# Stacking the last keys by eight heads, an activation table loaded ahead, and four dummy matmuls in a two-layer block kernel

**Profiler page.** One profiled execution on the slowest core, in us unless ns is written; L12 is line 12 of the kernel. 1 busy time (PEld: TensorE's weight loads), 2 busy tenths in 40 slices (PEclk: granted clock), 3 DMA queues, 4 the chain that ended last, 5 costly groups with the idle time before them and its releaser, 6 DMA issues.

```text
span 205.6 us, 3780 instructions; the slowest of 8 cores (204.6 to 205.6 us)
## 1 busy us (share of the span) xinstructions
PE 191.4 (93%) x1379; PEld 135.8 (66%) x1379; DVE 153.8 (75%) x366; ACT 118.0 (57%) x198; POOL 74.0 (36%) x112
## 2 busy tenths in 40 slices
PE   8997889799999999999997997989999999999994
PEld 2456678578999699699683745435455455555992
DVE  4989998856888568979897899899999959115121
ACT  7055964348618748734985676245575778856120
POOL 5128101568997757416824644006000000001000
PEclk9999999999999999999999999999999999999999
DMA  4999997100000000064028046860000000000001
GB/s 86 280 312 301 278 316 192 39 0 0 2 5 0 0 3 0 0 116 91 0 42 163 5 80 124 237 187 0 1 3 0 0 3 1 3 0 2 3 0 51
DMA packets 19586, 15.04 MB, mean 73 GB/s; under 512 B 13488, under 2 KB 17008, under 8 KB 19568
## 3 DMA queue, kind: packets, MB, share of 16 engines
q1 hardware_dynamic: 19568, 14.80, 28.2%
HBM read 11.38 MB, written 0.26 MB: 57 GB/s over the span
## 4 chain that ended last, share of the span: by engine, by line
PE 50%; DVE 29%; POOL 6%; ACT 6%; issue 6%; DMA 1%; SPq 0%; DVEq 0%; ACTq 0%; POOLq 0%
PE P L1718 7%; DVE pmax L1253 7%; PE P L2026 6%; PE P L2013 5%; PE P L1971 4%; PE P L1800 4%; PE P L1813 3%; PE P L1785 3%; PE P L1772 3%; PE P L2159 2%; POOL nrm L606 2%; PE P L1708 2%; PE P L1830 2%; DVE s_buf L1166 2%; DVE bn L842 1%
## 5 line engine op out<-in xcount | busy, mean ns | idle before, releaser
L1253 DVE TENSOR_REDUCE pmax<-P 128x1 f32<-128x512 f32 x64 | 40.3, 681 | 3.4 <-PE P L1971 3.2
L1670 ACT ACTIVATE s_buf<-P 128x1024 f32<-128x1024 f32 x32 | 31.0, 1021 | 13.6 <-PE P L2013 13.6
L1718 PE MATMUL P<-zeros_bf 128*128 128x512 bf16 x94 | 26.4, 416 | 1.3 <-DVE zeros_bf L934 1.0
L1971 PE MATMUL P<-work,q_st 96*128 96x512 bf16 x64 | 20.5, 382 | 2.9 <-DVE pmax L1253 1.2
L1813 PE MATMUL P<-w_hi,h_hi 128*128 128x256 f32 x64 | 19.2, 300 | 0.0
L1481 ACT ACTIVATE s_buf<-P,small 128x256 f32<-128x256 f32 x32 | 13.4, 469 | 9.5 <-PE P L1785 5.2
L1718 PEld LDWEIGHTS P<-zeros_bf 128*128 128x128 bf16 x94 | 9.6, 106 | 12.9 <-issue 4.2
L1813 PE MATMUL P<-w_hi,h_lo 128*128 128x256 f32 x64 | 18.1, 283 | 0.0
L1813 PE MATMUL P<-w_lo,h_hi 128*128 128x256 f32 x64 | 18.1, 283 | 0.0
L2026 PE MATMUL P<-s_buf,v_all 128*32 128x256 f32 x256 | 17.1, 385 | 0.2 <-ACT s_buf L1670 0.2
L1489 ACT ACTIVATE h_hi<-s_buf 128x512 fp32r<-128x512 f32 x16 | 9.8, 628 | 12.5 <-PE P L1813 12.3
(11 more groups left out here) (260 smaller groups left out, 428.9 us busy)
## 6 DMA issues: line engine op xcount, KB each, us to landing
v_all<-in_L_cond_W SPq DMA_DIRECT2D x2, 1024.0 KB, 17.5
work<-in_L_cond_adaln_w SPq DMA_DIRECT2D x1, 1536.0 KB, 23.6
s_buf<-in_L_cond_w_w SPq DMA_DIRECT2D x2, 640.0 KB, 7.3
work<-in_L_cond_Wm SPq DMA_DIRECT2D x1, 768.0 KB, 10.2
w_qkv<-in_L_cond_qkv_w SPq DMA_DIRECT2D x1, 768.0 KB, 14.7
s_buf<-in_L_cond_w_w SPq DMA_DIRECT2D x1, 704.0 KB, 4.1
x_tok<-in_x SPq DMA_DIRECT2D x2, 256.0 KB, 5.6
work<-in_L_cond_Wm SPq DMA_DIRECT2D x1, 512.0 KB, 5.7
```

The source lines that it names most:

```text
L1253: v.tensor_reduce(out=pmax[:, m, hd, t, half:half + 1], in_=bank, axis=AX.X, op=ALU.max).then_inc(bank_used, 1)
L1670: a.activation(probs[:, b % PROBS, :], (P01, P23)[b % 2][:, :], ACT.Exp).then_inc(p_ready, 1)
L1718: mm(bank, zeros_bf[:, :], zeros_bf[:, :].unsqueeze(1).to_broadcast([P, BANK // P, P]), start=True, stop=True)
L1971: return mm(bank, q_st[0:SP_ROWS, h, t * P:(t + 1) * P], k_st[0:SP_ROWS, h, half * BANK:(half + 1) * BANK], start=True, stop=True)
```

**Starting point.**

- time, median of 3: 207.31 us (207.29 to 207.39)
- the profiled execution's own time: 207.38 us
- its span on the slowest core (core 4): 205.6 us (cores 204.6 to 205.6)
- granted TensorE clock, by core: 0.998 to 1.0 of full
- busy: TensorE, VectorE, ScalarE, GpSimd: 191.4, 153.8, 118.0, 74.0 us

**Computes.**

```python
x_mod = _rms(x) * (1.0 + scale_msa[:, None, :]) + shift_msa[:, None, :]
q, k, v = jnp.split(x_mod @ qkv_w, 3, axis=-1)      # by head, 16 x 16
...
q, k = _rope(_rms(q, lnq_w), _rms(k, lnk_w), pos)
scores = jnp.einsum('bhqd,bhkd->bhqk', q, k) / jnp.sqrt(jnp.float32(Dh))
attn = jax.nn.softmax(scores, axis=-1)
attn_out = jnp.einsum('bhqk,bhkd->bhqd', attn, v)
...
x = x + gate_msa[:, None, :] * (attn_out @ proj_w + proj_b)
```

**Change tried.** The last unit's transposes and copies are ordered by groups of eight heads: heads 0 to 7 of both token tiles come first, one copied by ScalarE and one by VectorE, then heads 8 to 15 of both, copied by ScalarE. The next maxima wait for the first two copies alone, and those that use banks 4 and 5 for all four. Banks of the 13 maxima are listed by hand. The table load of the exponential stands ahead of the last value and query copies on ScalarE. Behind the scores of the first two blocks TensorE waits for the 23rd maximum and runs four dummies.

```diff
+WARM_BLOCKS = 4
-        def stack_banks(a):
-            return ((T_BANK, FF_OUT), (BU_BANK, S5_OUT))[a]
+        def stack_bank(a, e):
+            return ((T_BANK, FF_OUT), (P67[:, 0:BANK], S5_OUT))[a][e]
...
-        def all_stacked(eng):
+        def first_heads_stacked(eng):
             for u in STACKED:
                 stacked(eng, u)
-            eng.wait_ge(stk_act, 3 * OT)
-            eng.wait_ge(stk_dve, OT)
+            eng.wait_ge(stk_act, 2 * OT + 1)
+            eng.wait_ge(stk_dve, 1)
+
+        def all_stacked(eng):
+            first_heads_stacked(eng)
+            eng.wait_ge(stk_act, 2 * OT + 3)
...
-    bank = (2, 3, 1)[turn % 3] if i == 0 else (6, 7, 4, 5)[turn % 4] if i == 1 else ...
+    bank = (2, 3, 1)[turn % 3] if i == 0 else (7, 6, 7, 6, 5, 4, 7, 6, 5, 4, 7, 6, 5)[pos - EARLY] if i == 1 else ...
...
 # VectorE
             stream(early[7:9])
-            stack_in(0)
+            stack_in()                 # tile 1, heads 0 to 7
             stream(early[9:])
-            stack_in(1)
...
 # ScalarE
             roots(4)
+            a.activation(warm[:, :], zeros_bf[:, 0:1], ACT.Exp)
+            values_in(4)
             query_in(1, 0)
-            query_in(1, 1)
-            values_in(4)
             other_highs(4)
             other_mid(4)
-            stack_in(0)
-            stack_in(1)
-            a.activation(warm[:, :], zeros_bf[:, 0:1], ACT.Exp)
+            query_in(1, 1)
+            stack_in(0, 0, 1)
+            stack_in(0, 1, 2)
+            stack_in(1, 1, 3)
...
 # TensorE
             stream(early[8:])
+            stack_T(0, 0, stkT_act)
+            stack_T(1, 0, stkT_dve)
             pe.wait_ge(stk_act, 2 * OT)
-            stack_T(0)
-            pe.wait_ge(bank_used, max(pos for pos, _, _, bank, _ in early if bank == 1) + 1)
-            stack_T(1)
-            all_stacked(pe)
+            stack_T(0, 1, stkT_act)
+            stack_T(1, 1, stkT_act)
+            first_heads_stacked(pe)
             pe.wait_ge(v_ones_set, 2)
             pe.wait_ge(v_copied, NT)
+            pe.wait_ge(bank_used, max(pos for pos, _, _, bank, _ in early if bank == 1) + 1)
             for entry in STREAM[1]:
+                if entry[3] in (4, 5):
+                    all_stacked(pe)
                 stream([entry])
...
                     for i in range(PAIR):
                         scores(n, t + i)
+                    if b == 0:
+                        pe.wait_ge(bank_used, STREAM_FIRST)
+                        keep_warm(WARM_BLOCKS, S5_OUT)
                     stream(between)
```

More of the change, by code:

```diff
@@ L456, in plan_stream @@
                 for kind, arg in entries:
-                    bank = (2, 3, 1)[turn % 3] if i == 0 else (6, 7, 4, 5)[turn % 4] if i == 1 else (6, 7, 5)[turn % 3] if pos <= last_max else 6
+                    bank = (2, 3, 1)[turn % 3] if i == 0 else (7, 6, 7, 6, 5, 4, 7, 6, 5, 4, 7, 6, 5)[pos - EARLY] if i == 1 else (6, 7, 5)[turn % 3] if pos <= last_max else 6
                     turn += 1
@@ L1201, in split_of_last, with stack_in @@
                 v.tensor_tensor(out=sl[:, :, low_slot(u), :], in0=rest, in1=mid, op=SU).then_inc(low_last, 1)
[L1203 to L1207, removed]
+            def stack_in():
+                dve.wait_ge(stkT_dve, 1)
+                v.tensor_copy(stack_of(UNITS - 1, 1, slice(0, ST_ROWS), 0, 8),
+                              stack_bank(1, 0)[0:ST_ROWS, :].bitcast(BF16).rearrange("p (h q) -> p h q", h=8)).then_inc(stk_dve, 1)
             ff_residual(0)
@@ L1564, in query_in, with stack_in @@
                              query_bank(i)[0:ST_ROWS, :].bitcast(BF16).rearrange("p (h q) -> p h q", h=8), ACT.Copy).then_inc(stk_act, 1)
[L1566 to L1570, removed]
+            def stack_in(i, e, n):
+                act.wait_ge(stkT_act, 2 * OT + n)
+                a.activation(stack_of(UNITS - 1, i, slice(0, ST_ROWS), 8 * e, 8 * e + 8),
+                             stack_bank(i, e)[0:ST_ROWS, :].bitcast(BF16).rearrange("p (h q) -> p h q", h=8), ACT.Copy).then_inc(stk_act, 1)
             ff_columns(0)
@@ L1858, in stack_half, with stack_T @@
                 return ins
-            def stack_T(a):
+            def stack_T(a, e, ready):
                 pe.wait_ge(parts_copied, 3)
-                for e, ready in enumerate((stkT_act, stkT_dve)):
-                    stack_half(UNITS - 1, a, e, stack_banks(a)[e]).then_inc(ready, 1)
+                stack_half(UNITS - 1, a, e, stack_bank(a, e)).then_inc(ready, 1)
             def query_T(e, a):
```

**Outcome.** New time over old: 1.0023, so close to no change.

The changed kernel takes 207.75 us (median of 14 runs) against 207.24 us for the kernel before on the same chips: a ratio of 1.0023, 95% interval 1.0014 to 1.0031. It is slower by about half a microsecond. Three of the 14 executions ran in a slower state of the chip, near 229 us with the clock of one die at 0.82 to 0.90, and the ratio leaves them out.

The account below looks back on a forecast made before the run. The prediction took the chain between TensorE and VectorE as the bound, without much room: -1.0 us early start + 1.3 us VectorE idle = +0.3, taken as +0.15, giving 207.45 us, range 206.7 to 208.0; faster 0.22, same 0.46, slower 0.32.

Parts of the forecast that it names:

- The early start of the maxima: Behind the last key transposes: with heads 0 to 7 stacked first, the first maximum starts about 127.7 us on TensorE, removing 1.0 us.
- What of it reaches the 23rd maximum: At the run of eight maxima on VectorE: the 23rd ends at 137.2 us instead of 138.2.
- The gap: Behind the 23rd maximum: four dummies, about 0.9 us, and the next matmul, 0.39, leave VectorE idle 1.3 us, until 138.6.
- The sum, and the step that failed: Up to the third block's scores: -1.0 + 1.3 = +0.3 us before slack, taken as +0.15 for TensorE and VectorE alternating.
- The other side: Faster case, 0.22: early start the full 1.2 us, VectorE's idle time half hidden because TensorE's block work paces; 206.7 us.
- the bubble: VectorE's predicted idle time of 1.3 us behind the 23rd maximum, while TensorE runs four dummies and the next matmul.

**Why the prediction came near, and which steps missed.**

The main cause of the outcome: the kernel is 0.51 us (0.23%) slower because the four dummies, with their wait for the 23rd row maximum, stand inside a gap of VectorE that is on the chain. The new order of the stacks brings the 23rd maximum 0.82 us forward, and behind the 23rd VectorE then stands idle for 1.35 us, where the kernel before has no gap. With the same dummies released three maxima earlier the gap was 0.48 us and the time 206.97 us, level with the kernel before (ratio 0.9993). With the wait and the dummies alone put into the kernel before, the gap was 1.35 us again and the time 208.59 us, 1.35 more.

One stretch tells it for all kernels: from the start of the last unit's transposes to the matmul of the 27th maximum, which the third block's scores follow. It agrees within 0.02 us between the cores of one kernel. Each time stands against the kernel before on the same chips.

| kernel | stretch | against before | median time against before |
|---|---|---|---|
| before | 13.55 us | | |
| changed | 14.15 us | +0.60 | +0.51 |
| changed, the four dummies three maxima earlier | 13.29 us | -0.26 | -0.27 |
| changed, without wait and dummies | 13.29 us | -0.26 | +1.20 (clock fell) |
| changed, without them, with another order of banks | 13.00 us | -0.55 | -0.42 |
| the same, GpSimd's product of gate weights moved back | 13.00 us | -0.55 | -0.74 |
| changed, seven dummies instead of nine ahead of the first shift | 13.90 us | +0.35 | +0.28 |
| before, with wait and dummies alone | 15.00 us | +1.45 | +1.35 |

Point by point:

- **The early start of the maxima.** The prediction said that with the first eight heads stacked first, the next maximum starts near 127.7 us on TensorE, limited by the transposes, which removes 1.0 us. It started at 127.53 us instead of 128.73, 1.20 us earlier, 0.11 of which is the whole core being early: 1.09 us. The mechanism held.
- **What of it reaches the 23rd maximum.** The prediction carried 1.0 us on. The 23rd ended at 137.34 us against 138.27, 0.93 earlier, or 0.82 without the core's own offset. The 0.27 us between are lost at nine dummies ahead of the transposes of the first shift (the row maxima of the first four heads), which were sized for the old start: they run until 133.81, while the shift's last step was done at 133.43. The prediction didn't look at them. With seven the trace shows 0.26 us of it back; the time can't tell.
- **The gap.** The prediction gave 1.3 us, and VectorE stood idle for 1.35. From the start of the 23rd maximum to the start of the 24th it is 2.03 us (136.65 to 138.68) against 0.60 in the kernel before: 1.43 more, since maxima of 0.69 us that follow each other at once overlap by 0.09. The wait and the dummies are enough for the whole gap, as the prediction had it and as the kernel before shows when these two alone are put in. What it didn't see is a second hold behind the wait: the new list gives the 24th maximum the bank of the 23rd, and without wait and dummies 0.48 us of the gap stay. With another order of banks, and no wait, the gap is gone.
- **The sum, and the step that failed.** The prediction reached -1.0 + 1.3 = +0.3 us and then halved it to +0.15 for slack between TensorE and VectorE. There is none for a delay: the measured terms are -0.82 and +1.43, +0.60 us with rounding, and +0.51 us arrives in the median; the wait and the dummies alone are +1.45 in the stretch and +1.35 in the time. What follows the stretch takes the same 66.4 to 66.8 us in both kernels. The predicted 207.45 us is 0.3 below the measured 207.75, and that the range holds it owes something to its width of 1.3 us.
- **The other side.** The way to 206.7 us was an early start with the bubble half hidden by TensorE's block work. Nothing hid it.
- **Not seen: the clock.** The prediction priced the dummies as pure cost. Without them the kernel took 208.44 us (ratio 1.0063): on four of eight cores the granted clock went to 0.50, the 1.2 GHz level, at about 138 us, right after TensorE had been idle for 1.20 us and 0.35 us, and on the slowest it stayed there until past 144 us. Eight score matmuls took 1.92 us instead of 1.04. The Trainium skill, "TensorE: Matmul & The Clock Gate", Part 1, has these two levels and, for matmuls of 512 columns, 426.7 and 215.7 ns from start to start; the trace agrees in the scores' near doubling, and at full clock matmuls of 512 columns come 0.22 us apart. So with this order of banks dummies are needed in that pause, but not inside the gap of VectorE: at the earlier place the clock held in ten of eleven executions. With the other order of banks the idle times were 0.17 and 0.81 us, and the clock held without any dummies.
- **Not seen: what the other banks cost.** With the gap gone altogether the time was 206.82 us, not 206.3. The other order delays the 19th maximum's matmul and with it the first shift, by 0.28 us from the first maximum. On one core TensorE also waited 1.02 us for the second shift, behind GpSimd's product of late-loaded gate weights, but another core took 204.9 us without that wait against its 205.0. With the product moved back no core waited and the kernel took 206.58 us (ratio 0.9968 against 0.9980, with overlapping intervals), so what the move gains is not shown.

**What to carry to other kernels.**

Dummies that keep the clock belong in a pause of TensorE that another engine's work fills; tie them to the earliest event that makes their bank free, not to the last one of the stage, because behind the last one the other engine has run dry. Look first whether the pause can be shortened: here another order of banks made these dummies unnecessary. When a stage is pulled ahead, check three things behind it: dummies sized for the old start, the bank that the next item reuses, and the in-order engines that will now be reached before their loads land. Where the chain passes from engine to engine with hundredths of a microsecond between, take a delay at full size. And compare a stretch from its own first event on every core, not by times since the start of one core.

**What the runs showed of the hardware.**

The clock fell without a long pause. In the kernel without the dummies TensorE's idle times there were 1.19 to 1.20 us and then 0.35 us, on all eight cores. On cores 3, 5, 6 and 7 the clock was then at half, on the others it held. Cores 1 and 5 of that execution ran the same matmuls and reached the end of the 1.20 us at 137.17 and 137.15 us; core 1's clock held at 1.00, core 5's was 0.77 over 138 to 139 us and 0.50 over the next two. In the kernel after, TensorE was idle for 1.19 us ahead of its dummies and the clock held. What decides between cores isn't shown here.

A fall cost three of the cores about 1.6 us and the fourth about 3.0: from the 27th maximum's matmul to its end it was 68.0 us on the three and 69.4 on the fourth, against 66.3 to 66.5 on the cores whose clock held.

The load of the MLP's gate weights landed at different times on different cores of one execution: GpSimd, which waits for it, began its product between 137.60 and 141.30 us in the kernel with the other order of banks. Only on the core with the latest start did TensorE wait for the shift behind it.
